# Softmax over sparse attention in three passes a head: minimum plus scaled row, and relu against log counts raised in PSUM

### What is the reference?

```python
alpha = jnp.sum(jnp.concatenate([x_i, x_j], axis=-1) * att, axis=-1)   # a[node] + b[edge], per head
alpha = jax.nn.leaky_relu(alpha, NEG_SLOPE)                            # slope 0.2
amax = jax.ops.segment_max(alpha, node, num_segments=num_nodes)
alpha = jnp.exp(alpha - amax[node])
asum = jax.ops.segment_sum(alpha, node, num_segments=num_nodes)
alpha = alpha / (asum[node] + EPS)
...
msg1 = Binv[edge][:, None, None] * alpha[:, :, None] * x_i
out_e = jax.ops.segment_sum(msg1, edge, num_segments=num_edges)
```

### Which lines change?

The heads are split by parity, and each head now takes three passes. For an even head VectorE computes min(0.8·nb, 0.8·a) + 0.2·nb in one instruction (`nbe` and `nbr` are scaled once, at the start; `ai` is 0.8·a); terms that are constant along a row are left to the softmax, and are corrected in `k.u` at the end. The masked minimum and exp follow as before. For an odd head ScalarE computes relu(0.8·(a + b)), and VectorE subtracts from it a row held in PSUM (`raised`: negated log counts plus 0.2·nb of the head) and takes the maximum in the same instruction; a small instruction negates the maximum for exp. TensorE fills `raised`: for a bucket's first odd head by three f32 matmuls of the identity with the log counts, and for each odd head by three bf16 matmuls over 12 partitions that add the head's row (as a sum of three bf16 parts, each step the difference to the row before). There is one `raised` of three banks, so `OE` is packed in five. The log count buffers lie in `oeT`, and `rows` in `iota16`.

```diff
-        nb = sb("negative_b", [P, HEADS, HC], F32)
-        lc = sb("log_counts_in", [P, 2, HC], F32)
-        low = sb("low", [P, HALF, HC], F32)
+        nbo = sb("negative_b_odd", [P, HALF, HC], F32)
+        nbe = sb("negative_b_even_most", [P, HALF, HC], F32)
+        nbr = sb("negative_b_even_rest", [P, HALF, HC], F32)
+        lc = k.oeT[:, :, 0:HC]
+        over = sb("relu_odd", [P, HALF, HC], F32)
+        rows = k.iota16[0:3 * HALF, :].bitcast(BF16)
+        pick = sb("row_picks", [3 * HALF, HALF, P], BF16)
         Pb = sb("Pb", [P, HEADS, HC], F32)
-        a2 = sb("a2", [P, NTILE, 2 * HEADS], F32)
-        ai = sb("ai", [P, 2, 2 * HEADS], F32)
+        ai = sb("ai", [P, 2, HEADS], F32)
+        top = sb("top_odd", [P, 2, HALF], F32)
...
-        nt = sb("nt", [P, NTILE, HEADS], F32)
...
-        OE = ps("OE", [P, 2, 3 * BANK], F32)
-        s_b = sem("b_loaded")
+        OE = ps("OE", [P, 5 * BANK], F32)
+        raised = ps("raised_log_counts", [P, 3 * BANK], F32)
...
+        at = lambda g, c: g * 2 * BANK + c if c < 2 * BANK else 4 * BANK + g * (BANK // 2)
...
-            sp.dma_start(nb[:, :, :], k.bT[:, 0:HC].partition_broadcast(P)).then_inc(s_b, 16)
-            for u in range(2):
-                sp.dma_start(lc[:, u, :], k.LC[u, :, :]).then_inc(s_lc[u], 16)
+            by_head = k.bT[:, 0:HC].rearrange("(j s) n -> s j n", s=2)
+            for q in range(3):
+                sp.dma_start(Pb[q * HALF:(q + 1) * HALF, 1, :], by_head[1, :, :]).then_inc(s_row, 16)
+            for g in range(2):
+                js = slice(2 * g, 2 * g + 2)
+                sp.dma_start(nbe[:, js, :], by_head[0, js, :].partition_broadcast(P)).then_inc(s_be[g], 16)
+                sp.dma_start(nbo[:, js, :], by_head[1, js, :].partition_broadcast(P)).then_inc(s_bo[g], 16)
+                sp.dma_start(lc[:, g, :], k.LC[g, :, :]).then_inc(s_lc[g], 16)
...
-            dve.tensor_copy(a2[:, :, 0:HEADS], k.a[:, :, :]).then_inc(s_a2, 1)
-            dve.tensor_scalar(a2[:, :, HEADS:], k.a[:, :, :], -0.2, None, ALU.mult).then_inc(s_a2, 1)
-            dve.wait_ge(s_b, 16)
...
+            o(dve.tensor_copy(pick[:, :, :], step[:, :].unsqueeze(2).to_broadcast([R, HALF, P])))
...
+            x, rest = Pb[0:R, 1, :], Pb[0:R, 2, :]
+            second = Pb[0:R, 3, :].bitcast(BF16)[:, 0:HC]
+            dve.wait_ge(s_row, 48)
+            o(dve.tensor_scalar(x, x, 0.2, None, ALU.mult))
+            o(dve.tensor_copy(rows, x))
+            o(dve.tensor_tensor(rest, x, rows, ALU.subtract))
+            o(dve.tensor_copy(second, rest))
+            o(dve.tensor_tensor(rest, rest, second, ALU.subtract))
+            o(dve.tensor_scalar(rows, rows, part[:, 0:1], None, ALU.mult))
+            o(dve.scalar_tensor_tensor(rows, second, part[:, 1:2], rows, ALU.mult, ALU.add))
+            o(dve.scalar_tensor_tensor(rows, rest, part[:, 2:3], rows, ALU.mult, ALU.add))
+            dve.sem_inc(s_pick, 1)
+            for j in range(HALF):
+                dve.wait_ge(s_be[j // 2], 16)
+                dve.wait_ge(s_rest, j + 1)
+                dve.tensor_scalar(nbe[:, j, :], nbe[:, j, :], 0.8, None, ALU.mult).then_inc(s_most, 1)
+            dve.wait_ge(s_most, HALF)
             def leaky(i, u, h):
-                dve.wait_ge(s_low, i * HEADS + h + 1)
-                dve.scalar_tensor_tensor(Pb[:, h, :], nb[:, h, :], ai[:, u, h:h + 1], low[:, h % HALF, :],
-                                         ALU.subtract, ALU.min).then_inc(s_x, 1)
+                dve.scalar_tensor_tensor(Pb[:, h, :], nbe[:, h // 2, :], ai[:, u, h:h + 1], nbr[:, h // 2, :],
+                                         ALU.min, ALU.add).then_inc(s_even, 1)
             def masked(i, u, h):
-                dve.wait_ge(s_x, i * HEADS + h + 1)
+                if h % 2:
+                    dve.wait_ge(s_over, i * HALF + h // 2 + 1)
+                    dve.wait_ge(s_up, i * HALF + h // 2 + 1)
+                    dve.sem_inc(idle["dve"], 1)
+                    dve.tensor_tensor_reduce(Pb[:, h, :], over[:, h // 2, :], raised[:, 0:HC], 1.0, -CEIL, ALU.subtract, ALU.max,
+                                             top[:, u, h // 2:h // 2 + 1]).then_inc(s_m, 1)
+                else:
+                    dve.wait_ge(s_even, i * HALF + h // 2 + 1)
+                    dve.sem_inc(idle["dve"], 1)
+                    dve.tensor_tensor_reduce(Pb[:, h, :], Pb[:, h, :], lc[:, u, :], 1.0, CEIL, ALU.add, ALU.min,
+                                             ntop[:, u, h:h + 1]).then_inc(s_m, 1)
+            def negative(i, u, h):
+                dve.wait_ge(s_m, i * HEADS + h + 1)
                 dve.sem_inc(idle["dve"], 1)
-                dve.tensor_tensor_reduce(Pb[:, h, :], Pb[:, h, :], lc[:, u, :], 1.0, CEIL, ALU.add, ALU.min,
-                                         ntop[:, u, h:h + 1]).then_inc(s_m, 1)
+                dve.tensor_scalar(ntop[:, u, h:h + 1], top[:, u, h // 2:h // 2 + 1], -1.0, None, ALU.mult).then_inc(s_neg, 1)
...
                 dve.wait_ge(s_pm, i * 2 + g + 1)
                 dve.sem_inc(idle["dve"], 1)
+                if g == 0:
+                    dve.wait_ge(s_ai, i + 1)
+                    dve.sem_inc(idle["dve"], 1)
                 leaky(i, u, h)
-                leaky(i, u, h + 1)
-                if before:
-                    inverse(*last)
                 if g == 0:
                     dve.wait_ge(s_lc[u], loaded)
@@ -847,12 +911,15 @@
                     dve.sem_inc(idle["dve"], 1)
                 masked(i, u, h)
                 if before:
+                    inverse(*last)
+                masked(i, u, h + 1)
+                if before:
                     scale(*last)
+                negative(i, u, h + 1)
                 leaky(i, u, h + 2)
-                masked(i, u, h + 1)
-                leaky(i, u, h + 3)
                 masked(i, u, h + 2)
                 masked(i, u, h + 3)
+                negative(i, u, h + 3)
...
-            o(dve.tensor_tensor(k.u[:, :, 0:HEADS], k.a[:, :, :], nt[:, :, :], ALU.add))
-            o(dve.scalar_tensor_tensor(k.u[:, :, HEADS:], k.a[:, :, :], 0.2, nt[:, :, :], ALU.mult, ALU.add))
+            upper, lower = k.u[:, :, 0:HEADS], k.u[:, :, HEADS:]
+            o(dve.tensor_copy(parity(upper, 0), parity(lower, 0)))
+            o(dve.scalar_tensor_tensor(parity(upper, 1), parity(k.a, 1), 0.8, parity(lower, 1), ALU.mult, ALU.add))
+            o(dve.scalar_tensor_tensor(parity(lower, 0), parity(k.a, 0), -0.8, parity(lower, 0), ALU.mult, ALU.add))
             dve.wait_ge(s_pm, 2 * (NTILE + 1))
-            o(dve.tensor_copy(k.oeT[:, :, 0:HYPER], OE[:, :, 0:HYPER]))
+            pair = lambda t: t.rearrange("p (g n) -> p g n", g=2)
+            o(dve.tensor_copy(k.oeT[:, :, 0:2 * BANK], pair(OE[:, 0:4 * BANK])))
+            o(dve.tensor_copy(k.oeT[:, :, 2 * BANK:HYPER], pair(OE[:, 4 * BANK:])[:, :, 0:HYPER - 2 * BANK]))
...
-                act.activation(ai[:, u, :], row(a2, i), ACT.Copy).then_inc(s_ai, 1)
-            def lower(i, u, h, used):
+                act.activation(ai[:, u, :], row(k.a, i), ACT.Copy, scale=0.8).then_inc(s_ai, 1)
+            def relu(i, u, j, used):
+                h = 2 * j + 1
                 if used is not None:
-                    act.wait_ge(s_x, used)
+                    act.wait_ge(s_m, used)
                     act.sem_inc(idle["act"], 1)
-                if h == 0:
+                if j == 0:
                     act.wait_ge(s_ai, i + 1)
                     act.sem_inc(idle["act"], 1)
-                act.activation(low[:, h % HALF, :], nb[:, h, :], ACT.Identity, bias=ai[:, u, HEADS + h:HEADS + h + 1],
-                               scale=0.2).then_inc(s_low, 1)
+                act.activation(over[:, j, :], nbo[:, j, :], ACT.Relu, bias=ai[:, u, h:h + 1], scale=-0.8).then_inc(s_over, 1)
             def exp(i, u, h):
-                act.wait_ge(s_m, i * HEADS + h + 1)
+                if h % 2:
+                    act.wait_ge(s_neg, i * HALF + h // 2 + 1)
+                else:
+                    act.wait_ge(s_m, i * HEADS + h + 1)
                 act.sem_inc(idle["act"], 1)
-                act.activation(Pb[:, h, :], Pb[:, h, :], ACT.Exp, bias=ntop[:, u, h:h + 1], scale=-1.0,
+                act.activation(Pb[:, h, :], Pb[:, h, :], ACT.Exp, bias=ntop[:, u, h:h + 1], scale=1.0 if h % 2 else -1.0,
                                accum_out=asum[:, u, h:h + 1]).then_inc(s_e, 1)
             def keep(i, u):
                 act.wait_ge(s_xs, i * 2 + 2)
                 act.sem_inc(idle["act"], 1)
-                act.activation(row(nt, i), ntop[:, u, :], ACT.Copy)
+                act.activation(row(k.u, i)[:, HEADS:], ntop[:, u, :], ACT.Copy).then_inc(s_top, 1)
                 act.activation(row(k.rD, i), rs[:, u, :], ACT.Copy).then_inc(s_kept, 1)
             def half(i, u, g, before, more):
+                h = g * HALF
                 def ahead(j):
                     if g == 0:
```

(145 more changed lines are left out.)

### What did one profiled run look like?

The page is one execution under the profiler, slowest core; times in us unless marked ns, Lnnn a source line. Parts: engine busy times, 40 slices in busy tenths (PEclk is TensorE's granted clock), DMA queues, the critical chain, the costliest instruction groups (busy, mean ns, idle before and its releaser), DMA issues. The chain is left out here.

```text
span 7038.7 us, 109855 instructions
## 1 busy us (share of the span) xinstructions
PE 4425.0 (63%) x22368; PEld 2721.5 (39%) x22368; DVE 4548.9 (65%) x9569; ACT 2347.2 (33%) x4072; POOL 3506.3 (50%) x3296
## 2 busy tenths in 40 slices
PE   6999977776333333366566565555555655499962
PEld 3455533332000000244444444333333333488851
DVE  8999977777999999655555556333333335533345
ACT  0000024444999999311111112100000000266632
POOL 1000035564555555477777774566666664433354
PEclk9999999998666666677777777776777666799975
DMA  0000035665101100244554546334444454466322
GB/s 5 17 10 10 10 72 123 128 127 134 30 26 30 30 26 30 48 90 90 90 90 91 90 90 108 122 121 127 128 129 128 131 188 94 131 193 195 117 75 65
DMA packets 269649, 622.52 MB, mean 88 GB/s; under 512 B 73845, under 2 KB 141912, under 8 KB 261370
## 3 DMA queue, kind: packets, MB, share of 16 engines
q0 software_dynamic: 154032, 378.88, 25.0%
q1 hardware_dynamic: 108330, 210.72, 8.8%
q10 hardware_dynamic: 7200, 32.03, 1.1%
HBM read 402.96 MB, written 187.10 MB: 84 GB/s over the span
## 5 line engine op out<-in xcount | busy, mean ns | idle before, releaser
L112 POOL DMA_INDIRECT slots_by_target<-pay,target_slot x831 | 948.5, 1141 | 669.8 <-PE OE L966 429.5
L1043 POOL DMA_INDIRECT rowsS<-hyperedge_rows,idxS x928 | 1051.3, 1133 | 390.6 <-issue 248.8
L1499 POOL DMA_INDIRECT rows<-h_table,idxT x880 | 908.4, 1032 | 515.9 <-PE pm L1519 259.4
L1519 PE MATMUL pm<-rows,ohT 128*128 128x257 f32 x1760 | 724.9, 560 | 612.1 <-DVE big L1580 333.8
L1580 DVE TENSOR_TENSOR big<-big,pm 128x257 f32 x880 | 372.3, 423 | 929.3 <-issue 728.4
L966 PE MATMUL OE<-Pb,xs 128*32 128x512 f32 (+1 forms) x2352 | 409.1, 859 | 738.9 <-DVE xs L830 469.8
L1519 PEld LDWEIGHTS pm<-rows,ohT 128*128 128x128 f32 x1760 | 425.8, 271 | 890.8 <-issue 831.4
L656 PE MATMUL running<-onehot_edge,onehot_node 128*128 128x512 bf16 (+1 forms) x2784 | 573.6, 358 | 209.2 <-SPq L588 150.1
L448 PE MATMUL placed_sums<-onehot_tile,onehot_row 128*128 128x464 f16 x3328 | 670.8, 360 | 0.3 <-DVE onehot_tile L515 0.3
L1096 PE MATMUL pmS<-rowsS,ohS 128*128 128x256 f32 x1856 | 630.0, 500 | 51.2 <-issue 28.6
L605 POOL DMA_DIRECT2D log_counts<-snap x49 | 46.7, 954 | 1128.6 <-ACT snap L683 1128.6
(11 more groups left out here) (345 smaller groups left out, 7345.3 us busy)
## 6 DMA issues: line engine op xcount, KB each, us to landing
expert_inputs<-zeroE SPq DMA_DIRECT2D x64, 1024.0 KB
w_resident<-in_L_gnn_w_dram SPq DMA_DIRECT2D x128, 512.0 KB
log_counts<-snap POOLq DMA_DIRECT2D x49, 625.5 KB
negative_log_counts<-log_counts ACTq DMA_DIRECT2D x49, 625.5 KB, 3.3
negative_log_counts<-no_edge POOLq DMA_DIRECT2D x49, 625.5 KB
log_counts_in<-negative_log_counts SPq DMA_DIRECT2D x49, 625.5 KB
xt<-expert_inputs POOLq DMA_DIRECT2D x161, 128.0 KB, 2.4
expert_outputs<-ye POOLq DMA_DIRECT2D x161, 128.0 KB, 2.4
```

The costliest lines, as they stand in the source:

```text
L112: self.pool.indirect_dma_start(self.table[:, :], bass.IndirectOffsetOnAxis(ap=self.slot[:, c:c + 1], axis=0), self.pay[:, c, :], None, bou ...
L1043: pool.indirect_dma_start(rows[:, n % B, q, :], None, k.OEB[:, :], bass.IndirectOffsetOnAxis(ap=idx[:, n * Q + q:n * Q + q + 1], axis=0), ...
L1499: pool.indirect_dma_start(rows[:, n % B, q, 0:FEAT], None, k.H[:, :], bass.IndirectOffsetOnAxis(ap=idx[:, n * Q + q:n * Q + q + 1], axis=0 ...
L1519: pe.matmul(pm[:, q, 0:FEAT + 1], oh[:, u, q, :], rows[:, u, q, :], start=True, stop=True).then_inc(s_mm, 1)
```

### How fast was the old version?

| | us |
|---|---|
| time, median of 3 runs (range) | 7045.99 (7043.32 to 7048.71) |
| the profiled execution, its own time | 7040.24 |
| its span in the trace | 7038.7 |
| mean granted TensorE clock, share of full speed | 0.785 |
| VectorE, first to last start of the leaky pass (L811) in the softmax | 1740.2 to 2867.4 |
| busy over the span: PE / PEld / DVE / ACT / POOL | 4425.0 / 2721.5 / 4548.9 / 2347.2 / 3506.3 |

### What did the forecast say?

VectorE was taken to bound the softmax stage: 98 × (11.52 − 9.2) = 227 us saved, less 49 for the stall and about 15 for setup, leaves 163, so 6885 us, range 6830 to 6965.

### Did it help?

Run time went down by 1.9%.

The changed kernel takes 6910.28 us (median, 6900.35 to 6920.68) against 7044.66 us for the kernel before in the same comparison: a ratio of 0.9808, 95% interval 0.9798 to 0.9819, or 134 us less. The profiled execution after spans 6890.9 us at a mean granted TensorE clock of 0.809.

A forecast was written before the change was run, and what follows sets the result against it.

The forecast's parts named there:

- VectorE bounds the stage: Softmax stage before the change: VectorE busy all 200 us of the stretch, ScalarE 194; a half bucket takes 11.52 us.
- a pass is worth 1.44 us: Softmax stage: a leaky pass has 1.51 us by itself, but neighbours overlap, so removing one saves about 1.44.
- The negations and the PSUM operand: VectorE's half bucket: two negations with their waits and the PSUM operand add some 0.5 us.
- VectorE's half bucket: Softmax stage: falls from 11.52 to 8.65 us with two leaky passes off, about 9.2 with additions; 98 halves save 227 us.
- A stall of 0.6 to 1 us a bucket: Bucket's first odd head, waiting for messages, identity, then row; clock rises part way; 49 us subtracted over 49 buckets.
- The setup at the start of the stage: Start of the softmax stage: longer setup costs about 15 us.
- The clock rose with the denser TensorE work: TensorE in the softmax stage: denser work should raise the clock from 0.62 part of the way.
- nearly to tie with VectorE: ScalarE's half bucket: six passes of 1.34 make 8.0 us, plus about 1 us small work, against VectorE's about 9.2.
- A stall of 2 to 3 us a bucket: First odd head with TensorE cold, clock staying at 0.62: about 80 to 110 us of the gain would be left.
- A PSUM operand at half rate: VectorE's reduce gives back 2.9 us a half; with a 3 us stall a bucket, about 7190 us; slower's chance 0.04.

### Why was the prediction right on the time and wrong in parts of its working?

The forecast was 6885 us (6830 to 6965); the kernel takes 6910.28, 134 us less than before instead of the 161 forecast.

The main cause of the gain: in the softmax stage VectorE was busy without a break, and the change takes four of its sixteen long passes a bucket off it. Each was worth 1.44 us from start to start, 5.74 us of a bucket's 23.04, or 281 us over 49 buckets. The stage became 128 us shorter. About 150 us came back as waits between VectorE's own instructions and between VectorE and TensorE: 52 us between a minimum pass and the masked pass right behind it, 53 us for the negations of the odd heads' maxima, 45 us at the start of each bucket, where VectorE waits for TensorE's messages (the matmuls that add xsᵀ·P into `OE`).

- That VectorE bounds the stage, and that a pass is worth 1.44 us rather than its 1.51, was right. VectorE's and ScalarE's remaining passes took at most 0.02 us longer each.
- The negations and the PSUM operand were said to add some 0.5 us a half bucket. That was right in size, 0.54, all of it the negations. The masked pass takes 1446 ns with a PSUM operand and 1464 ns from SBUF, so the PSUM operand cost nothing. The Trainium skill, in "Perfetto Trace Analysis", section "Optimizing Scalar/DVE Operations", gives VectorE about 60 ns of access overhead on SBUF and about 125 ns on PSUM; this trace does not show that difference for this pass.
- The step that failed in the sum is VectorE's half bucket, put at 9.2 us: 8.65 for the passes that remain, and the 0.5. Without the wait for messages it took 9.75 ((20.47 − 0.96) / 2). The 9.2 left out that a minimum pass now stands directly before the masked pass that reads it: 1.70 us from start to start instead of 1.44, twice a half, 52 us in all. The order before had kept another head's pass between the two. With TensorE's messages cut to 226 of 1250 columns and the matmuls by the identity left out, putting the minimum passes in pairs took 36 us off; 19 of the 52 moved behind the negations. The Trainium skill, in "VectorE: DVE Perf Modes", section "The DRAIN you can't avoid", measured eight tensor_copies in a row at 13.88 us, with a semaphore after each or only after the last, so that it cost nothing extra there. This trace differs: behind a pass that it waits for, a pass starts after 1.70 us, and after 1.44 where the wait is for an earlier one, so that passes of 1.51 us overlap. For these passes the measurement decides.
- A stall of 0.6 to 1 us a bucket was put at the first odd head, whose masked pass needs what TensorE writes into the one PSUM buffer after its messages: the log counts by an identity matmul, then the head's row. The size came out, 0.95, but by luck, since the wait is another one. VectorE waits at the bucket's first even head, for the messages that still read that head's buffer; before the 196 masked passes of odd heads it never sat idle. With the identity matmuls left out the stage kept its length (997.6 against 995.0 us from first to last minimum pass, though at a lower TensorE clock).
- The setup at the start of the stage was put at 15 us more and took 3.
- The clock rose with the denser TensorE work from 0.62 to 0.74, part of the way, as forecast. It did so unevenly: 2.31 us for one half's messages, 4.39 us for the other's.
- ScalarE was said nearly to tie with VectorE. It is busy 170 of 200 us to VectorE's 180, and most of its idle time waits for VectorE.
- Two side sums of the forecast do not come out of their own terms. A stall of 2 to 3 us a bucket would have left 114 to 65 us of the gain, not 110 to 80: 227 − 98 − 15 and 227 − 147 − 15, with 227 for the shorter half buckets and 15 for the setup. A PSUM operand at half rate (2.9 us a half) with a stall of 3 us a bucket would have made about 7265 us, not 7190: 98 × (9.2 + 2.9 − 11.52) + 147 + 15 = 219 us more than before. Neither happened.

So the total is closer than its parts: the 54 us that the half bucket was short of (98 × 0.55) were partly made up by 12 us of setup and 4 us of stall that were put too high.

What each item is worth when it is removed is less than what it occupies, because VectorE and TensorE form a loop: scaling, row, messages, and the next bucket's first minimum. (What the stage lost or gained is measured here from the first to the last minimum pass.) With the negations left out, which occupy 53 us, the stage lost 31 us; 13 of the rest went into a longer wait for messages (57.4 instead of 44.5 us), 9 are not explained. With 14 matmuls of zero weights added a bucket in TensorE's idle time and the minimum passes in pairs, the masked passes' waits vanished and the stage grew by 57 us (54 against the zero matmuls alone), since the messages then started later and VectorE waited 133.5 us for them. With the messages cut and the identity left out, 24 us came off; 22 us of idle time stayed at that place, which no run here explains.

### What carries over to other kernels?

When a pass is taken off a saturated engine, write down the new order of its instructions and look at each neighbour: an instruction that now reads what the one just before it wrote, or a tiny one that ends a group, can expose a wait that the removed pass had hidden (here 52 and 53 us). Then check every buffer that another engine still reads, not only the new one: here the engine that became faster waited 45 us for an old buffer and never for the new one. In a loop through two engines a reordering can cost more than it saves (here putting the minimum passes in pairs cost 54 us with TensorE's full work in the loop and gained 36 us with it cut), so find out first which part of the loop is on the path.

### What did the runs show of the hardware?

The granted clock of two stretches of the kernel after (the column before the last two):

```profile
2203.50:2208.80 5.30, 5.30 (x27) 1.15 (x26) 4.50 (x7) 4.55 (x8) 0.44 (x1) 0.50 0.00 0
...
2214.80:2217.00 2.20, 2.20 (x25) 0.63 (x24) 2.01 (x2) 2.20 (x3) 1.66 (x1) 1.00 0.01 0
```

Within one bucket 24 matmuls of the same shapes ran at the lower level (1.2 GHz) in 4.39 us after TensorE had been idle for 4.31 us, and at full clock (2.4 GHz) in 2.31 us behind an idle time of 1.8 us. So TensorE's slack before VectorE's result is paid for again, as slower work when the result has come. Two stretches of the kernel with 14 zero matmuls in that gap, one bucket's messages and the identity matmuls that followed:

```profile
2211.50:2213.70 2.20, 2.20 (x25) 0.62 (x24) 2.01 (x2) 2.20 (x3) 1.60 (x1) 1.00 0.01 0
2216.00:2219.80 3.80, 3.80 (x6) 1.55 (x6) 3.08 (x4) 3.20 (x6) 3.19 (x3) 0.57 0.53 169
```

The clock was 1.00 through the messages and fell to 0.57 behind an idle time of 2.14 us: the identity matmuls took 4.03 instead of 2.34 us. The bucket before had met nearly the same idle time (2.09 us) without loss. In this loop the level was not fixed by the last gap alone.
